# Two whole attention pairs per batch, a fill and a drain written out, and the adjacency loaded ahead of the weights

### What does this kernel compute?

```python
h = relu(layernorm(x)); x = x + L0(h)
    # L0: A = adj + I;  d = A.sum(-1) ** -0.5;  (d[:,None] * A * d[None,:]) @ h @ W0.T + b0
h = relu(layernorm(x)); x = x + L1(h)
    # L1: h1 = h @ w;  e = leaky_relu(h1 @ a_src [:,None] + h1 @ a_dst [None,:], 0.2)
    #     e = where(adj > 0, e, -inf);  softmax(e) @ h1
h = relu(layernorm(x)); x = x + L2(h)
    # L2: res = si[:,None] + sj[None,:] + adj * w_r + g_b;  (res @ h) @ W2 + bias2
h = relu(layernorm(x)); x = x + L3(h)
    # L3: y = h @ V0 + sum over k = 1, 2, 3 of (adj^k @ h) @ Vk, for two equal adjacencies
return x
```

### Which lines change?

The loads of the nine small weights move behind the adjacency and the first two batches of x. The first batch's norm and split are made in two halves, its split on DVE alone, and its first propagation waits for the columns of the adjacency that it reads. Making the mask, splitting the adjacency and preparing the weights become steps of the ordered lists. The fill is written out to the end of what were iterations 0 and 1, the loop runs three times (t = 2, 3, 4), and the drain holds the rest, all in new orders with a new bank order. WHOLE gets a second pair, so batches 0 to 6 have two split pairs and two whole ones. Many calls of the helper wait() become direct waits for the same value.

```diff
-LOOP_FROM, LOOP_TO = 2, B - 4
+LOOP_FROM, LOOP_TO = 2, B - 3
...
-WHOLE = (PAIRS - 1,)
+WHOLE = (PAIRS - 2, PAIRS - 1)
...
                 sp.dma_start(a_nat[:, i, :], adj[i * P:(i + 1) * P, :]).then_inc(adj_in[i], 16)
                 if i == 1:
                     sp.dma_start(xc[:, :, :], x[0].rearrange("(k p) c -> p k c", p=P)).then_inc(x_in, 16)
-                if i == HT - 1:
-                    for dst, src in ((w_stage[:, 0, :], W0), (w_stage[:, 1, :], w1), (w2[:, :], W2),
...
             sp.dma_start(x_1, x[1].rearrange("(k p) c -> p k c", p=P)).then_inc(x_1_in, 16)
+            for dst, src in ((w_stage[:, 0, :], W0), (w_stage[:, 1, :], w1), (w2[:, :], W2),
...
+                sp.dma_start(dst, src).then_inc(w_in, 16)
...
+            def first_norm(h):
+
+                act.wait_ge(ln_step[0], LN_STEPS[0])
+                for k in range(h * HT, (h + 1) * HT):
+                    last = nc.scalar.activation(hn[:, k, :], xc[:, k, :], ACT.Relu,
+                                                bias=nb[0][:, k:k + 1], scale=rstd[0][:, k:k + 1])
+                last.then_inc((first_ready, h_ready[0])[h], 1)
...
+            def first_split(h):
+
+                rows = slice(h * HT, (h + 1) * HT)
+                dve.wait_ge((first_ready, h_ready[0])[h], 1)
+                nc.vector.tensor_copy(g_hi[:, rows, :], hn[:, rows, :]).then_inc((first_step, g_hi_done)[h], 1)
+                dve.wait_ge((first_step, g_hi_done)[h], 1)
+                nc.vector.tensor_tensor(g_lo[:, rows, :], hn[:, rows, :], g_hi[:, rows, :].bitcast(f32),
+                                        ALU.subtract).then_inc((first_step, g_lo_done)[h], 1)
```

VectorE's list in the fill, up to the first batch's split:

```diff
             def fill():
 
-                split_g(0)
+                adjacency_low(0)
+                make_mask(0)
+                make_mask(1)
+                adjacency_low(1)
+                make_mask(2)
+                make_mask(3)
+                norm_stats(0, 0)
+                adjacency_low(2)
+                prepare_weights()
+                round_identity()
+                adjacency_low(3)
+                adjacency_low(4)
+                adjacency_low(5)
+                first_split(0)
+                adjacency_low(6)
+                first_split(1)
+                make_mask(4)
+                adjacency_low(7)
```

ScalarE's:

```diff
             def fill():
 
-                apply_norm(0, 0)
+                sum_rows(0)
+                sum_rows(1)
+                adjacency_high(0)
...
+                sum_rows(5)
+                sum_rows(6)
+                sum_rows(7)
+                first_norm(0)
+                adjacency_high(4)
+                adjacency_high(5)
+                adjacency_high(6)
+                first_norm(1)
+                adjacency_high(7)
```

TensorE's first propagation, its fill and its iteration:

```diff
             def l0_propagate(b, h, part):
+                if known(b) and b == 0:
+                    pe.wait_ge(at_lo_done, (HT, T)[h])
+                    if part == 0:
+                        pe.wait_ge(ident_r_done, 1)
+                        pe.wait_ge(first_step, 2)
+                    else:
+                        pe.wait_ge(g_lo_done, 1)
+                elif part == 0:
+                    pe.wait_ge(g_lo_done, b + 1)
                 if part == 0:
-                    wait(pe, g_lo_done, b + 1)
                     take(f"L0p{h}", b)
...
             def fill():
 
+                turn_adjacency(0)
...
+                turn_adjacency(7)
                 l0_propagate(0, 0, 0)
                 l0_propagate(0, 0, 1)
                 l0_propagate(0, 1, 0)
+                turn_w0()
                 l0_propagate(0, 1, 1)
...
             def iteration(t):
-                turn_p(t - 1, 3)
-                rows_out(t + 1, "L0w", "L0p", 1, ot0, w0t)
-                attend(t - 1, 0)
...
+                turn_back(t - 1, 0)
+                l0_propagate(t + 2, 0, 0)
                 turn_p(t, 1)
+                l0_propagate(t + 2, 0, 1)
                 l1_turn(t + 1, 1)
...
             fill()
-            for t in range(0, LOOP_FROM):
-                iteration(t)
             with pe.Fori(LOOP_FROM, LOOP_TO) as t:
-                iteration(t)
-            for t in range(LOOP_TO, B - 1):
                 iteration(t)
             drain()
```

More of the change, by code:

```diff
@@ L84, in side_fills @@
 def side_fills():
-    order = FILL_STEPS + [(step, t + offset) for t in range(B - 1) for step, offset in SIDE_STEPS
-                          if 0 <= t + offset < B] + DRAIN_STEPS
+    order = FILL_STEPS + [(step, t + offset) for t in range(LOOP_FROM, LOOP_TO)
+                          for step, offset in SIDE_STEPS] + DRAIN_STEPS
     fills, counts = {}, [0, 0]
@@ L581, in _, with sum_rows @@
         def _(act):
-            for i in range(T):
+            def sum_rows(i):
                 act.wait_ge(adj_in[i], 16)
@@ L604, in apply_norm @@
                 if L == 1:
-                    wait(act, x1_stored, 16 * (b + 1))
+                    act.wait_ge(x1_stored, 16 * (b + 1))
                 if L == 2:
@@ L625, in stage_h1 @@
                 if exists(b - 1):
-                    wait(act, *filled("D1", b - 1))
+                    act.wait_ge(*filled("D1", b - 1))
                 bank, n = side(f"h1_{k}", b)
@@ L636, in split_h1 @@
                 wait(act, pv_done, PAIRS * b)
-                wait(act, *drained("h1_2", b))
+                act.wait_ge(*drained("h1_2", b))
                 nc.scalar.activation(h1_hi[:, :].rearrange("p (k c) -> p k c", c=C), h1s[:, :, 0:C],
@@ L658, in exponential @@
             def exponential(b, i):
-                wait(act, scored, T * b + i + 1)
+                act.wait_ge(scored, T * b + i + 1)
                 if i == 0:
@@ L669, in pt_high @@
                 wait(act, pv_done, PAIRS * b + p - 1)
-                wait(act, p_tr, T * b + i + 1)
+                act.wait_ge(p_tr, T * b + i + 1)
                 dst, done = (pt_hi, p_hi) if split(b, p) else (pt_full, p_out[a])
@@ L685, in read_moments @@
             def read_moments(b):
-                wait(act, moments_done, b + 1)
+                act.wait_ge(moments_done, b + 1)
                 wait(act, moments_turned, b)
@@ L691, in spread_hw @@
             def spread_hw(b):
-                wait(act, hw_full, b + 1)
+                act.wait_ge(hw_full, b + 1)
                 wait(act, hw_added, b)
@@ L698, in apply_norm3 @@
                 wait(act, ln3_step, (b + 1) * LN3_STEPS)
-                wait(act, w3_step, 6)
+                act.wait_ge(w3_step, 6)
                 if b < GROUP:
@@ L702, in apply_norm3 @@
                 else:
-                    wait(act, ring_full, RING["V", b - 1, T - 1] + 1)
+                    act.wait_ge(ring_full, RING["V", b - 1, T - 1] + 1)
                 for k in range(T):
@@ L726, in stage_high @@
             def stage_high(g, s, i):
-                wait(act, ring_free, RING["S", g, s, i] + 1)
+                act.wait_ge(ring_free, RING["S", g, s, i] + 1)
                 nc.scalar.activation(uu_hi[(g + s + 1) % 2][:, i, :], flat(v[:, s, i, :, :]),
@@ new lines, in fill @@
+                stage_h1(1, 1)
+                pt_high(0, 2)
+                pt_high(0, 3)
+                exponential(0, 5)
+                stage_h1(1, 2)
+                spread_d(1, 0)
+                exponential(0, 6)
+                pt_high(0, 4)
+                spread_d(1, 1)
+                pt_high(0, 5)
+                exponential(0, 7)
+                evacuate_av(0, 0)
+                pt_high(0, 6)
+                pt_high(0, 7)
+                apply_norm(3, 0)
+                exponential(1, 0)
@@ new lines, in fill @@
+                evacuate(3, "L0p", 1, ot0)
+                stage_h1(2, 1)
+                pt_high(1, 3)
+                apply_norm(0, 2)
+                exponential(1, 5)
+                pt_high(1, 4)
+                stage_h1(2, 2)
+                spread_d(2, 0)
+                exponential(1, 6)
+                pt_high(1, 5)
+                spread_d(2, 1)
+                apply_norm(3, 1)
+                read_moments(0)
+                exponential(1, 7)
+                exponential(2, 0)
@@ new lines, in iteration @@
+                pt_high(t, 7)
+                evacuate(t - 1, "L2p", 1, ot2)
+                apply_norm(t + 3, 0)
+                evacuate(t + 2, "hT", 0, h1t)
+                pt_high(t + 1, 0)
+            def drain():
+                exponential(B - 3, 1)
+                split_h1(B - 3)
+                exponential(B - 3, 2)
+                pt_high(B - 3, 1)
+                evacuate_av(4, 1)
+                copy_h1(B - 3)
+                evacuate(B - 1, "L0p", 0, ot0)
+                pt_high(B - 3, 2)
+                stage_h1(B - 2, 0)
+                exponential(B - 3, 3)
+                evacuate(B - 2, "hT", 1, h1t)
+                pt_high(B - 3, 3)
+                exponential(B - 3, 4)
+                exponential(B - 3, 5)
+                evacuate(B - 1, "L0p", 1, ot0)
+                apply_norm(4, 2)
```

(251 more changed lines are left out.)

655 lines of the change are left out of this document (382 added, 273 removed), and 10 rows, old and new, of tables (DRAIN_STEPS, FILL_STEPS).

### What did one profiled run look like?

The page is one execution under the profiler, slowest core; times in us unless marked ns, Lnnn a source line. Parts: engine busy times, 40 slices in busy tenths (PEclk is TensorE's granted clock), DMA queues, the critical chain, the costliest instruction groups (busy, mean ns, idle before and its releaser), DMA issues. The chain is left out here.

```text
span 838.9 us, 12322 instructions
## 1 busy us (share of the span) xinstructions
PE 770.2 (92%) x4249; PEld 662.2 (79%) x4249; DVE 496.4 (59%) x1360; ACT 393.4 (47%) x800; POOL 254.4 (30%) x384
## 2 busy tenths in 40 slices
PE   4594879999999999999799697999999999999998
PEld 4474679988998889988679575888888888888886
DVE  4424786879988889798978648622324443222211
ACT  5434757765767667676665357611313442111100
POOL 2452432665635746444311345100101110000000
PEclk7599898999999999999999899999999999999999
DMA  7010020100111011100101030030000010000011
GB/s 271 8 51 26 1 76 0 52 29 23 51 50 51 7 45 51 51 26 1 51 1 73 4 127 22 1 126 1 1 0 14 26 38 26 0 1 1 0 51 51
DMA packets 24023, 31.13 MB, mean 37 GB/s; under 512 B 1312, under 2 KB 18720, under 8 KB 23968
## 3 DMA queue, kind: packets, MB, share of 16 engines
q1 hardware_dynamic: 23968, 30.41, 10.5%
HBM read 17.83 MB, written 12.58 MB: 36 GB/s over the span
## 5 line engine op out<-in xcount | busy, mean ns | idle before, releaser
L1561 PE MATMUL tr<-uu_hi,at_lo 128*128 128x512 f32 x384 | 149.8, 390 | 0.2 <-DVE uu_lo L1134 0.2
L1561 PE MATMUL tr<-uu_lo,at_hi 128*128 128x512 f32 x384 | 149.4, 389 | 0.0
L1561 PE MATMUL tr<-uu_hi,at_hi 128*128 128x512 f32 x384 | 149.4, 389 | 0.0
L989 DVE SCALAR_TENSOR_TENSOR tm<-d_row,s_col 128x1024 f32<-128x1024 f32 x64 | 95.3, 1507 | 5.2 <-PE tr L1340 3.0
L728 ACT ACTIVATE uu_hi<-v 128x512 fp32r<-128x512 f32 x32 | 20.2, 631 | 153.1 <-DVE v L1147 153.1
L1561 PEld LDWEIGHTS tr<-uu_hi,at_lo 128*128 128x128 f32 x384 | 72.1, 188 | 15.2 <-issue 0.3
L1147 DVE TENSOR_TENSOR v<-tr,v 128x512 f32<-128x512 f32 x32 | 22.1, 691 | 104.5 <-PE tr L1561 104.5
L1561 PEld LDWEIGHTS tr<-uu_hi,at_hi 128*128 128x128 f32 x384 | 72.1, 188 | 14.9
L1561 PEld LDWEIGHTS tr<-uu_lo,at_hi 128*128 128x128 f32 x384 | 72.1, 188 | 14.8
L663 ACT ACTIVATE tm<-tm,dm 128x1024 f32<-128x1024 f32 x64 | 73.3, 1146 | 15.8 <-DVE dm L998 13.5
L1340 PE MATMUL tr<-ident,tm 128*128 128x128 f32 x512 | 69.1, 283 | 11.6 <-DVE pt_lo L1008 8.8
(11 more groups left out here) (156 smaller groups left out, 1708.9 us busy)
## 6 DMA issues: line engine op xcount, KB each, us to landing
a_nat<-in_adj SPq DMA_DIRECT2D x8, 512.0 KB, 7.9
x_scratch<-xa SPq DMA_DIRECT2D x8, 512.0 KB, 4.7
xb<-x_scratch SPq DMA_DIRECT2D x8, 512.0 KB, 3.4
x_scratch<-xb SPq DMA_DIRECT2D x8, 512.0 KB, 2.6
xg<-x_scratch SPq DMA_DIRECT2D x8, 512.0 KB, 5.2
out<-xg SPq DMA_DIRECT2D x16, 256.0 KB, 2.3
xc<-in_x SPq DMA_DIRECT2D x7, 512.0 KB, 3.9
tm<-in_x SPq DMA_DIRECT2D x1, 512.0 KB, 9.4
```

The lines of the kernel that those rows point to most:

```text
L989: nc.vector.scalar_tensor_tensor(out=tm[:, i % 4, :], in0=d_row[:, :], scalar=s_col[:, i:i + 1], in1=d2_row[:, :], op0=ALU.add, op1=ALU.ma ...
L1561: last = nc.tensor.matmul(ring[n % 4][:, :], w[:, j, i * P:(i + 1) * P], m[:, j, :], start=(j == 0 and w is at_lo), stop=(j == T - 1 and m ...
```

### What were the times without the change?

| | before |
|---|---|
| profiled execution | 841.07 us, span 838.9 us |
| PE busy | 770.2 us (92%) |
| PE weight load busy | 662.2 us (79%) |
| DVE busy | 496.4 us (59%) |
| ACT busy | 393.4 us (47%) |
| POOL (GpSimd) busy | 254.4 us (30%) |
| first 34.8 us: PE busy, granted clock | 14.42 us, 0.67 |
| 20 to 40 us: granted clock | 0.52 |
| 160 to 468 us: PE, DVE busy | 295.86 and 266.40 us of 308 |
| 468 to 530 us: PE busy | 51.15 us of 62 |
| 530 to 839 us (layer 3): PE busy | 305.31 us of 309 |

### What happened to the run time?

The kernel needs nearly the same time, 0.45% less.

The changed kernel takes 839.11 us (median of 6 runs, 837.26 to 840.07) against 842.9 us for the kernel before (6 runs). The ratio is 0.9955, 95% interval 0.9942 to 0.9968: about 3.8 us faster, where 16.7 us was forecast, and outside the range of 815 to 838 us. The profiled execution took 840.07 us, the slowest of the six; that of before took 841.07 us. So the two spans, 838.2 and 838.9 us, lie closer together than the medians, and the traces are read for where time goes.

A forecast was written before the change was run, and what follows sets the result against it. TensorE's ordered list was taken to bound the kernel, busy for 770.2 of 838.9 us. Start, fill, drain and whole pairs summed as 842.7 - 7 - 10 - 4 + 4, about 826 us, range 815 to 838 us.

The forecast's parts named there:

- The start: Before the first propagation: earlier adjacency loads and a shorter norm and split bring it from 34.88 to 27-28 us, gaining 7 us.
- strongest case for a longer time: Engines' new fixed orders wait for one another, above all ScalarE's adjacency copies behind the first norm: 847 us; slower, chance 0.06.
- Half of the fill's idle time: Between 53 and 160 us: next batches' propagation and attention fill half of TensorE's 20.7 us idle, gaining 10 us.
- The loop: In the loop TensorE is nearly full (295.86 of 308 us), so little expected from VectorE losing two 1.2 us subtractions per batch.
- The drain: TensorE's idle time, 10.9 us from 468 to 530 us and some before it, gives perhaps 4 us.
- The whole pair: On TensorE a whole pair takes about 3.6 us against 2.9 split: 0.6 to 0.7 us in seven batches, 4 us lost.

### Why was the prediction wrong?

**The direction was right and the size was not.** The forecast was 826 us, 16.7 us less than before; the kernel takes 839.11 us, 3.8 us less (ratio 0.9955).

**The main cause.** The whole gain comes from the new start (the adjacency loaded ahead of the weights, the first batch's norm and split in halves and without GpSimd), and the second whole pair and the new orders behind it gave back about half. With the start put alone into the old kernel the time was 835.52 us, ratio 0.9915, that is 7.1 us faster. With the second whole pair as well it was 838.63 us, ratio 0.9948. The changed kernel, which adds the new orders of fill, loop and drain, has 0.9955. The pair and the orders together took back 0.0040 of the ratio, 3.4 us. The split between the two is less sure: the interval of the start alone ends at 0.9939 and that of start and pair begins at 0.9930.

In what follows, the moments of a batch are TensorE's first step of layer 2 for it, and the period is the time from the moments of one batch to those of the next in the loop. The times within a kernel are from one execution each.

**The start, forecast at 7 us with the first propagation at 27 to 28 us: the sum came out, partly by luck.** Alone in the old order the start brought 7.1 us. But its first propagation came at 29.3 us (34.9 before), which is 5.6 us, and in the changed kernel at 30.07 us, 4.8 us. The earlier loads and row sums did shorten the path: the first norm started at 21.40 us and not at 28.34, and the 7.96 us for which TensorE had waited for GpSimd's split are gone. What the forecast left out is the turning of the adjacency, which now ends last. It waited 5.72 us for VectorE, which prepares the weights ahead of the fourth block, while the last weight was there only at 21 us. With the preparation moved back the first propagation came at 28.75 us, still not at 28: now ScalarE's copies of the adjacency stood behind the first norm, which the forecast had named as its strongest case for a longer time. The end came no earlier (ratio 0.9982), and the second batch's propagation ran at a granted clock of 0.90 and not 1.00 and lost 1.7 us. The rest of the 7.1 us was not in the forecast at all: without the long wait ahead of it the first half of the first propagation took 7.3 us at a granted clock of 1.00, and before it 8.8 us at 0.75.

**Half of the fill's idle time, forecast at 10 us: this step failed.** The idle time of TensorE between 53 and 160 us, 20.7 us, was taken for time that a better order could fill. It fell by 1.9 us, and the lead over the kernel before grew by 2.1 us, from 4.8 us at the first propagation to 6.9 us at the moments of batch 0. The longest single wait stayed, 9.6 us for the second batch's norm of layer 1 (8.4 us before): its chain runs through TensorE, VectorE, GpSimd and ScalarE. The idle time was counted, and what ended it was not followed. The new fill reached the first moments at 162.7 us, against 167.9 us in the old orders with the same start and pairs. But the old orders with the same start and one whole pair were there at 162.7 us too, and see the next point.

**The loop, forecast to change by the pair's TensorE work only: the forecast left out the new order.** A loop that was 99% full was taken as fixed at its work, while the diff rewrote its order. The period went from 53.5 to 55.2 us. From the moments of batch 0 to those of batch 3 the changed kernel takes 165.9 us, and the old orders with the same start and the same pairs 160.3 us: 5.6 us lost, about what the new fill had gained on them. TensorE's work is the same in both (160.5 and 160.3 us busy); the rest is waiting. The wait that shows, 1.7 us for ScalarE's copy behind layer 2's norm, isn't the cause by itself: with two of TensorE's steps exchanged it vanished, 1.6 us of other waits took its place, and the period stayed at 55.1 us. Which neighbouring steps of the four lists make the new loop late was not isolated.

**The drain, forecast at 4 us: no gain, and rather a loss.** From the moments of batch 3 to layer 3 the kernel before takes 218.5 us with TensorE idle for 21.2 us, and the changed kernel 219.4 us with 21.1 us idle. The old orders with the new start and two whole pairs take 217.1 us with 18.4 us idle. In the changed kernel two waits for GpSimd's low part of u, 3.1 and 4.9 us, stand where the old one waited 6.4 us for ScalarE's pt_full.

**The whole pair, forecast at 0.6 to 0.7 us each and 4 us in all: the unit was right, the sum was made in the wrong way.** TensorE's busy time per iteration grew by 0.6 us. In the old loop that cost nothing, since VectorE's two subtractions fewer removed the 0.7 us that TensorE waited for it: with the pair alone in the old kernel the period stayed at 53.4 to 53.5 us and the ratio was 1.0016 (1.0000 to 1.0032). In the new orders the pair even pays: with one whole pair put back there the period rose to 55.8 us and the time to 847.41 us. With the new start and the old orders the pair made the kernel 3.1 us longer (838.63 against 835.52 us), and the traces show 2.8 us of that in the fill: behind a wait of 7.2 us the first one ran at a granted clock of 0.55 and took 6.4 us, where a split pair had taken 3.6. The Trainium skill, "TensorE: Matmul & The Clock Gate", section "What's actually happening", gives an idle array 1.2 GHz and a busy one 2.4 GHz. The trace agrees, as a whole pair took 3.5 us in the loop, where TensorE hardly waits, at a granted clock of 1.00.

### What carries over to other kernels?

When a diff rewrites the order of a loop, price the loop's period as a change of its own, even where its engine is 99% busy: here 1.7 us an iteration undid what the new fill had won. Before idle time in a fill is counted as gain, follow what ends the longest wait in it; if that is a chain through four engines, an order on one engine doesn't fill it. And measure the start, the operation and the order of such a change apart: here the start alone was better than all of it.

### What did the runs show of the hardware?

GpSimd and VectorE slow each other. The timeline of the kernel after, first VectorE, then GpSimd:

```profile
71.60 1.28 DVE L1185 SCALAR_TENSOR_TENSOR tm<-d_row,s_col 128x1024 f32<-128x1024 f32 x1 [1.17 <-ACT d_row L700]
72.93 1.22 DVE L1194 CUSTOM_DVE_ANT_0 tm<-mask,tm 128x1024 f32<-128x1024 bf16 x1
...
76.51 3.40 DVE L1194 CUSTOM_DVE_ANT_0 tm<-mask,tm 128x1024 f32<-128x1024 bf16 x1
...
71.38 0.20 POOL L319 TENSOR_TENSOR lt<-lt 128x8 f32<-128x8 f32 x1
71.66 1.28 POOL L321 TENSOR_TENSOR lt<-lt 128x8 f32<-128x8 f32 x1
...
76.49 2.34 POOL L498 TENSOR_TENSOR g_lo<-hn,g_hi 128x1024 fp32r<-128x1024 f32 x1
```

The score (line 1194) takes 1.22 us at 72.93 us, where GpSimd has only operations on 128x8 elements, and 3.40 us when it begins 0.02 us behind GpSimd's 128x1024 subtraction. An operation of GpSimd on 128x8 elements takes 1.28 us and not 0.20 when it meets VectorE's 128x1024 operation of 71.60 us, and ends within 0.1 us of it. Which of these operations meet depends on the order: in the four kernels with the old orders none of the 64 scores took more than 1.28 us, and in the four with the new orders eight took from 2.25 to 3.41 us, one of them in each iteration of the loop (mean of all 64: 1424 ns after, 1223 ns before). The Trainium skill, "GPSIMD Engine Reference", section "1. Specifications", says that GpSimd shares its SBUF interfaces with VectorE and contends with instructions of it that have two SBUF inputs. The score and the step ahead of it are such instructions, and the trace agrees. No run has the new loop without these meetings, so their part in its 1.7 us stays open.
